# The EMA similarity as two columns of the key buffer, earlier weight transfers, and nine normalisations on GpSimd

### What is the reference?

```python
def attn(x, ema_out):                       # x is layernormed
    out = gelu(x)
    out_norm = normalize(out)               # rows, l2
    ema_sim = einsum('btd,d->bt', out_norm, normalize(ema_out))
    sim_mat = einsum('btd,bsd->bts', out_norm, out_norm)
    seq_sim = max(where(s < t, sim_mat, -2.0), axis=-1)
    seq_sim = where(has_past, seq_sim, ema_sim)
    familiarity = w_seq * seq_sim + (1 - w_seq) * ema_sim
    return out * (1 - alpha + alpha * exp(-tau * familiarity))[..., None]

def ffn(x, weight, gate_w, lora_U, lora_V): # x is layernormed
    gate = softmax(x @ gate_w.T)
    base = x @ weight.T
    t = einsum('nh,erh->ner', x, lora_U)
    return base + einsum('ne,eor,ner->no', gate, lora_V, t) / 16

x = x + attn(layernorm(x), ...)
x = x + ffn(layernorm(x), ...)
```

### What does the change do?

The EMA vector, normalised, is written as two columns (the same one twice) in front of the keys in `kT`, and every key moves by two columns. For the 12 slots with m % 4 != 3 the first step of half 0 begins at column 0, so that its bank holds the EMA similarity in its first column; its maximum is taken from column 2 on, and the bank is taken again only after `ema_column` has read it. The four other slots keep the matmul of one column. The weights' transfers move to the head of GpSimd's list, the base weights first, behind the landing of the first x tile. `NORM` gives nine normalisations to GpSimd (none before), `EVAC` and `ZEVAC` are dealt out anew, and the lists of all engines are reordered.

```diff
-NORM = "DDDDDAAAAAADDADAAAADAADDDADAAADA"
-EVAC = "DAADDADDDADAAADADAADAAADDDDAAADA"
-ZEVAC = "AAAAADADDDADADD"
+NORM = "PDDDDADPADAPDPAPAAAPAAPAPPDADDDD"
+EVAC = "DDDADADADADDADDDADAADDAAAADAAADD"
+ZEVAC = "AADDADAAAAAADAA"
...
+def with_ema(m):
+
+    return m % 4 != 3
...
-    kT = sb("kT", [128, NCHUNK, T], BF16)
+    kT = sb("kT", [128, NCHUNK, 2 + T], BF16)
...
+    def key_columns(m, i, s):
+        w = step_width(m, i)
+        if s == 0 and with_ema(m):
+            return 512 * i, w + (2 if i == NSTEP[m] - 1 else 0)
+        return 2 + 2048 * s + 512 * i, w
+
+    ema_unit = {2 * QF[m]: m for m in range(NP) if with_ema(m)}
...
-        def weights():
+        def gate_weights():
             e.dma_start(ugb[:, :, :], ugd.rearrange("(c q) o -> q c o", q=128)).then_inc(d_ug, 16)
+
+        def base_weights():
+            e.wait_ge(d_xm[0], 16)
             e.dma_start(wTb[:, :, :], wtd.rearrange("(c q) o -> q c o", q=128)).then_inc(d_w, 16)
+
+        def lora_weights():
             e.dma_start(vPb[:, :], vpd).then_inc(d_vp, 16)
...
-        constants(); var1(0, 0); ema_norm(); rstd1(0, 0); shift1(0, 0); weights(); var1(0, 1)
-        floor1(0, 0); rstd1(0, 1); var1(1, 0); inverse1(0, 0); shift1(0, 1); rstd1(1, 0); var1(1, 1)
...
+        base_weights(); gate_weights(); var1(0, 0); lora_weights(); rstd1(0, 0); var1(0, 1)
+        shift1(0, 0); constants(); rstd1(0, 1); var1(1, 0); ema_norm(); rstd1(1, 0); shift1(0, 1)
+        floor1(0, 0); shift1(1, 0); inverse1(0, 0); var1(1, 1); normalise(0, 0); rstd1(1, 1); var1(2, 0)
...
-            with_ema = s == 0 and i == min(1, NSTEP[m] - 1)
-            if with_ema and m >= 1:
-                e.wait_ge(q_ecol, m)
+            ema_alone = s == 0 and i == min(1, NSTEP[m] - 1) and not with_ema(m)
+            if ema_alone and m >= 4:
+                e.wait_ge(q_ecol, m - 3)
             if n >= 3:
                 e.wait_ge(q_red, n - 2)
+            if n - 3 in ema_unit:
+                e.wait_ge(q_ecol, ema_unit[n - 3] + 1)
+            query = 2 + 128 * m
             for c in range(NCHUNK):
-                mm = e.matmul(psq[:, n % 3, 0:w], kT[:, c, 128 * m:128 * m + 128],
-                              kT[:, c, 2048 * s + 512 * i:2048 * s + 512 * i + w], start=(c == 0),
-                              stop=(c == NCHUNK - 1 and not last), skip_group_check=True)
-                if with_ema:
-                    em = e.matmul(psm[:, 0:1], kT[:, c, 128 * m:128 * m + 128], emaf[:, c:c + 1],
+                mm = e.matmul(psq[:, n % 3, 0:w], kT[:, c, query:query + 128], kT[:, c, col:col + w],
+                              start=(c == 0), stop=(c == NCHUNK - 1 and not last), skip_group_check=True)
+                if ema_alone:
+                    em = e.matmul(psm[:, 0:1], kT[:, c, query:query + 128], kT[:, c, 0:1],
                                   start=(c == 0), stop=(c == NCHUNK - 1), skip_group_check=True)
...
-            e.reduce_max(cmax[:, m, 2 * i + s:2 * i + s + 1], psq[:, n % 3, 0:w], axis=AX.X).then_inc(q_red, 1)
+            first = 2 if n in ema_unit else 0
+            e.reduce_max(cmax[:, m, 2 * i + s:2 * i + s + 1], psq[:, n % 3, first:w], axis=AX.X).then_inc(q_red, 1)
...
-        stats(0, 0); ema_square(); moments(0, 0); ema_sum(); scalars(); stats(0, 1); ema_keys()
-        moments(0, 1); stats(1, 0); moments(1, 0); stats(1, 1); moments(1, 1); normalise(0, 0)
-        stats(2, 0); key_evac(0, 0); moments(2, 0); stats(2, 1); step_max(0, 0, 0); ema_column(0)
...
+        stats(0, 0); moments(0, 0); stats(0, 1); moments(0, 1); ema_square(); stats(1, 0); ema_sum()
+        moments(1, 0); stats(1, 1); scalars(); ema_keys(); moments(1, 1); stats(2, 0); stats(2, 1)
+        moments(2, 0); moments(2, 1); stats(3, 0); key_evac(0, 0); moments(3, 0); normalise(0, 1)
...
```

More of the change, by code:

```diff
@@ new lines, in pool_program @@
+        rstd1(2, 1); inverse1(1, 0); shift1(2, 1); floor1(1, 1); var(3); inverse1(1, 1); rstd(3)
+        shift(3); floor1(2, 0); inverse1(2, 0); floor1(2, 1); inverse1(2, 1); gate_exp(0); var(4)
+        rstd(4); shift(4); floor(3); inverse(3); h_var(0); normalise(3, 1); h_rstd(0); gate_exp(1)
+        h_shift(0); floor(4); inverse(4); gate_exp(2); var(5); rstd(5); shift(5); h_var(1)
+        softmax_exp(0); h_rstd(1); h_shift(1); floor(5); h_var(2); inverse(5); h_rstd(2)
+        normalise(5, 1); h_shift(2); var(6); gate_exp(3); rstd(6); shift(6); softmax_exp(1); h_var(3)
@@ new lines, in pool_program @@
+        floor(6); h_rstd(3); inverse(6); h_shift(3); normalise(6, 1); var(7); rstd(7); shift(7)
+        softmax_exp(2); gate_exp(4); floor(7); inverse(7); h_var(4); normalise(7, 1); h_rstd(4); var(8)
+        h_shift(4); rstd(8); shift(8); gate_exp(5); softmax_exp(3); var(9); floor(8); rstd(9)
+        inverse(8); shift(9); h_var(5); h_rstd(5); h_shift(5); softmax_exp(4); gate_exp(6); var(10)
+        rstd(10); gate_exp(7); shift(10); floor(9); inverse(9); normalise(9, 1); h_var(6); h_rstd(6)
@@ new lines, in pool_program @@
+        h_shift(6); floor(10); inverse(10); h_var(7); softmax_exp(5); h_rstd(7); h_shift(7); var(11)
+        rstd(11); shift(11); var(12); rstd(12); shift(12); floor(11); inverse(11); gate_exp(8)
+        normalise(11, 0); softmax_exp(6); var(13); rstd(13); floor(12); shift(13); inverse(12); h_var(8)
+        normalise(12, 0); h_rstd(8); normalise(12, 1); h_shift(8); var(14); gate_exp(9); rstd(14)
+        floor(13); shift(14); inverse(13); softmax_exp(7); h_var(9); h_rstd(9); h_shift(9); var(15)
@@ new lines, in pool_program @@
+        rstd(15); gate_exp(10); shift(15); floor(14); inverse(14); h_var(10); h_rstd(10); h_shift(10)
+        softmax_exp(8); lines(); gate_exp(11); softmax_exp(9); floor(15); inverse(15); h_var(11)
+        h_rstd(11); h_shift(11); gate_exp(12); softmax_exp(10); h_var(12); h_rstd(12); h_shift(12)
+        softmax_exp(11); gate_exp(13); h_var(13); h_rstd(13); h_shift(13); softmax_exp(12); gate_exp(14)
+        softmax_exp(13); h_var(14); h_rstd(14); h_shift(14); softmax_exp(14); h_rstd(15); h_shift(15)
@@ L506, in pe_program @@
[L506 to L511, removed]
@@ new lines, in pe_program @@
+        key_transposes(4, 1); similarity(4, 0, 0); similarity(4, 0, 1); gated_transpose(0)
+        z_transposes(1); similarity(4, 1, 0); lora_out(0); similarity(4, 1, 1); key_transposes(5, 0)
+        lora_gate(1); base(1); key_transposes(5, 1); similarity(5, 0, 0); z_transposes(2)
+        similarity(5, 0, 1); gated_transpose(1); similarity(5, 1, 0); lora_gate(2); lora_out(1)
+        key_transposes(6, 0); similarity(5, 1, 1); key_transposes(6, 1); similarity(6, 0, 0)
+        z_transposes(3); base(2); similarity(6, 0, 1); gated_transpose(2); similarity(6, 1, 0)
@@ new lines, in pe_program @@
+        key_transposes(7, 0); lora_gate(3); lora_out(2); similarity(6, 1, 1); key_transposes(7, 1)
+        similarity(7, 0, 0); z_transposes(4); base(3); similarity(7, 0, 1); gated_transpose(3)
+        similarity(7, 1, 0); lora_gate(4); lora_out(3); key_transposes(8, 0); similarity(7, 1, 1)
+        base(4); key_transposes(8, 1); gated_transpose(4); similarity(8, 0, 0); z_transposes(5)
+        lora_out(4); similarity(8, 0, 1); similarity(8, 1, 0); key_transposes(9, 0); lora_gate(5)
+        similarity(8, 1, 1); similarity(8, 2, 0); key_transposes(9, 1); base(5); key_transposes(10, 0)
@@ new lines, in pe_program @@
+        similarity(8, 2, 1); similarity(9, 0, 0); key_transposes(10, 1); gated_transpose(5)
+        similarity(9, 0, 1); z_transposes(6); lora_out(5); similarity(9, 1, 0); lora_gate(6)
+        z_transposes(7); similarity(9, 1, 1); base(6); key_transposes(11, 0); similarity(9, 2, 0)
+        similarity(9, 2, 1); similarity(10, 0, 0); key_transposes(11, 1); gated_transpose(6)
+        similarity(10, 0, 1); similarity(10, 1, 0); key_transposes(12, 0); lora_out(6); lora_gate(7)
+        similarity(10, 1, 1); key_transposes(12, 1); similarity(10, 2, 0); similarity(10, 2, 1)
@@ new lines, in pe_program @@
+        key_transposes(13, 0); base(7); key_transposes(13, 1); gated_transpose(7); similarity(11, 0, 0)
+        similarity(11, 0, 1); z_transposes(8); lora_out(7); similarity(11, 1, 0); lora_gate(8)
+        key_transposes(14, 0); similarity(11, 1, 1); key_transposes(14, 1); similarity(11, 2, 0)
+        z_transposes(9); similarity(11, 2, 1); gated_transpose(8); z_transposes(10)
+        similarity(12, 0, 0); lora_gate(9); similarity(12, 0, 1); similarity(12, 1, 0)
+        similarity(12, 1, 1); similarity(12, 2, 0); similarity(12, 2, 1); similarity(12, 3, 0); base(8)
@@ new lines, in pe_program @@
+        gated_transpose(9); similarity(12, 3, 1); lora_out(8); similarity(13, 0, 0)
+        key_transposes(15, 0); lora_gate(10); similarity(13, 0, 1); key_transposes(15, 1)
+        similarity(13, 1, 0); z_transposes(11); similarity(13, 1, 1); base(9); gated_transpose(10)
+        similarity(13, 2, 0); lora_out(9); similarity(13, 2, 1); lora_gate(11); similarity(13, 3, 0)
```

(150 more changed lines are left out.)

130 lines of the change are left out of this document (18 added, 112 removed).

### Where does the old version spend its time?

One profiled execution on the slowest core, in us unless ns is written; L12 is line 12 of the kernel. 1 busy time (PEld: TensorE's weight loads), 2 busy tenths in 40 slices (PEclk: granted clock), 3 DMA queues, 4 the chain that ended last, 5 costly groups with the idle time before them and its releaser, 6 DMA issues.

```text
span 259.0 us, 5514 instructions; the slowest of 8 cores (255.5 to 259.0 us)
## 1 busy us (share of the span) xinstructions
PE 222.9 (86%) x1618; PEld 127.0 (49%) x1618; DVE 194.6 (75%) x454; ACT 142.1 (55%) x181; POOL 106.1 (41%) x205
## 2 busy tenths in 40 slices
PE   0002478799999999999999999999999999999993
PEld 0002365456575655555655555555564545544441
DVE  0487888999899989999999975967747554484742
ACT  2049898897799899794953529497130110001030
POOL 0396745555756545545273631434122402201400
PEclk9999997999999999999999999999999999999999
DMA  4799999400535712912602020202000101120033
GB/s 113 258 343 178 232 251 244 107 4 38 208 108 221 246 79 84 329 80 82 245 1 84 1 84 0 85 0 84 0 3 0 81 30 54 81 84 0 0 121 127
DMA packets 10174, 28.27 MB, mean 109 GB/s; under 512 B 2720, under 2 KB 2720, under 8 KB 10144
## 3 DMA queue, kind: packets, MB, share of 16 engines
q1 hardware_dynamic: 7632, 25.27, 27.2%
q0 software_dynamic: 2224, 2.64, 7.2%
q10 hardware_dynamic: 288, 0.01, 0.1%
HBM read 22.16 MB, written 8.39 MB: 118 GB/s over the span
## 4 chain that ended last, share of the span: by engine, by line
PE 81%; issue 6%; DMA 3%; DVE 3%; POOL 3%; ACT 1%; DVEq 1%; ACTq 0%; POOLq 0%
PE psq L417 45%; PE psb L459 19%; PE ptr L392 5%; DMA emacb<-emac 3%; PE psf L442 3%; PE ptr L399 2%; PE psb L473 2%; PE psb L493 1%; PE psq L459 1%; PE psq L426 1%; DVE kT L595 1%; DVE st L579 1%; DVE st L578 0%; POOL inv L270 0%; POOL ugb L246 0%
## 5 line engine op out<-in xcount | busy, mean ns | idle before, releaser
L417 PE MATMUL psq<-kT 128*128 128x512 bf16 (+3 forms) x640 | 133.4, 353 | 3.1 <-ACT kT L836 1.8
L417 PEld LDWEIGHTS psq<-kT 128*128 128x128 bf16 x640 | 60.4, 100 | 55.7 <-issue 4.9
L606 DVE TENSOR_REDUCE cmax<-psq 128x1 f32<-128x512 f32 (+3 forms) x80 | 48.2, 604 | 25.7 <-PE psq L417 17.4
L459 PE MATMUL psb<-wTb,z2T 128*128 128x512 bf16 x224 | 50.6, 379 | 0.0
L320 POOL TENSOR_TENSOR lexp<-cE,lsub 128x8 f32<-128x8 f32 x15 | 25.4, 1696 | 51.4 <-DVE lsub L667 51.2
L392 PE MATMUL ptr<-identb,ktok 128*128 128x128 bf16 x256 | 21.4, 232 | 16.9 <-DVE ktok L589 11.0
L459 PEld LDWEIGHTS psb<-wTb,z2T 128*128 128x128 bf16 x224 | 21.4, 98 | 23.5
L815 ACT ACTIVATE gm<-xm,nb,rs 128x1024 f32<-128x1024 f32 x15 | 18.5, 1236 | 22.8 <-DMA y<-gm 10.6
L392 PEld LDWEIGHTS ptr<-identb,ktok 128*128 128x128 bf16 x256 | 17.6, 104 | 21.5 <-issue 18.0
L855 ACT ACTIVATE tgTb<-psf 128x128 bf16<-128x128 f32 x16 | 4.4, 274 | 40.7 <-PE psf L464 40.7
L848 ACT ACTIVATE z2tok<-gm,hnb,hrs 128x1024 bf16<-128x1024 f32 x15 | 18.5, 1234 | 10.9 <-POOL hnb L313 10.9
(11 more groups left out here) (119 smaller groups left out, 314.5 us busy)
## 6 DMA issues: line engine op xcount, KB each, us to landing
xm<-x SPq DMA_DIRECT2D x16, 512.0 KB, 7.5
xo<-x SPq DMA_DIRECT2D x16, 512.0 KB, 8.2
y<-gm SPq DMA_DIRECT2D x15, 512.0 KB, 2.7
wTb<-wt POOLq DMA_DIRECT2D x1, 2048.0 KB, 34.0
y<-gm SPq DMA_DIRECT2D x2, 256.0 KB, 2.1
ugb<-ug POOLq DMA_DIRECT2D x1, 272.0 KB, 13.0
vPb<-vp POOLq DMA_DIRECT2D x1, 256.0 KB, 34.5
identb<-ident SPq DMA_DIRECT2D x1, 32.0 KB, 9.6
```

The source lines that it names most:

```text
L417: mm = e.matmul(psq[:, n % 3, 0:w], kT[:, c, 128 * m:128 * m + 128], kT[:, c, 2048 * s + 512 * i:2048 * s + 512 * i + w], start=(c == 0), ...
L459: e.matmul(ps[:, o, :], z2T[:, m % 2, c, :], wTb[:, c, 512 * o:512 * o + 512], start=(c == 0), stop=False, skip_group_check=True)
L606: e.reduce_max(cmax[:, m, 2 * i + s:2 * i + s + 1], psq[:, n % 3, 0:w], axis=AX.X).then_inc(q_red, 1)
```

### How long did it take before?

| | before |
|---|---|
| time, median of 3 runs (lowest to highest) | 260.77 us (260.0 to 261.47) |
| profiled execution: its time / span of its slowest core | 260.52 us / 259.0 us |
| busy: TensorE, weight loads, VectorE, ScalarE, GpSimd | 222.9, 127.0, 194.6, 142.1, 106.1 us |
| matmul `psm<-emaf,kT` (one column), L421 | x128, 173 ns each |
| normalisation `ktok<-gm,inv` on VectorE, L589 / on ScalarE, L830 | 743 ns / 1148 ns |
| powers `lexp` on GpSimd, 128x8, L320 | 1696 ns |
| `wTb<-wt` (2048 KB), issue to landing | 34.0 us |

### What happened to the run time?

The edit cost 2.1% of the run time.

| | time, median | before, same chip | ratio (95% interval) |
|---|---|---|---|
| the change | 266.20 us (265.08 to 267.63) | 260.69 us | 1.0213 (1.0147 to 1.0280) |

The change is slower by 5.5 us. The profiled execution took 267.08 us, the span of its slowest core is 265.3 us (core 3).

The account below looks back on a forecast made before the run. Until about 60 us the feeding chain (statistics, gelu, squares, normalisation, key copy) was taken to bound the kernel, then TensorE, full in 100 to 140 us. Sum: 260.8 - 2.5 - 2.5 = 255.8 us, range 251.5 to 260.

Parts of the forecast that it names:

- the one on the head: Head: moments ahead of EMA work save ScalarE about 5 us; early weights and later key copy count against it; 2.5 counted.
- The collision: Head, from about 7 us: 2 MB of weights share the DMA engines with the x tiles, counted against the 5 us gain.
- late first gelu: Head: first gelu could start only at 13.40 us, VectorE standing 2.37 us for the EMA vector; this should mostly go.
- ScalarE's second wait: Head, after the first gelu: ScalarE stood another 2.99 us; with first-tile moments ahead of EMA work it should mostly go.
- The EMA columns: TensorE: 96 of 128 one-column matmuls removed at 24 ns each, 2.3 us, perhaps 3; 2.5 us in the sum.
- The strongest way to the other side: Slow GpSimd normalisations delay powers, x tiles land late behind weights, TensorE waits some 5 us more: 263 us; slower 0.12.

### Why was the prediction wrong?

The prediction was 255.8 us, faster by 5, from two gains of 2.5 us each, one from 96 small matmuls that TensorE no longer executes and one from shorter waits at the head of the kernel; measured were 266.20 us, slower by 5.5 (ratio 1.0213, interval 1.0147 to 1.0280).

**The main cause: the base weights' transfer, brought forward by 6 us.** It was issued at 8.53 us instead of 14.66, and shared the DMA engines with the x tiles that the head needed next. From 10 to 20 us the x tiles got 159 GB/s, for 287 before. VectorE took up the third tile at 24.78 us instead of 18.64, after a wait of 7.74 us for its transfer, and the eighth transfer of x stood 22.18 us in the chain of waits that ends with the kernel's last instruction. With the weights put back behind the first tile's shift, and everything else of the change kept, the kernel took 257.61 us: 8.6 us less. With the early weights alone, in the kernel before, it took 268.44 us for 261.22: 7.2 us more. With only the 2048 KB of base weights put back it took 257.68 us, so the cost is that transfer, and not the time GpSimd spends issuing the two others at the head. Across the cores the spans ran from 257.6 to 265.3 us with the early weights and from 253.5 to 255.8 with the late ones: the slowest core lost most. Whether the transfer's bytes or its packets' turns count was not parted.

**The step that failed** is the one on the head: "2 MB of weights now share the DMA engines with the x tiles ... I count 2.5 us of the 5". The collision was seen and priced at about half of a 5 us gain; it cost 8.6 us and the whole gain with it. The page of before had a first price: the DMA engines were full, at 7 to 9 tenths, in six of the seven slices to 45 us, so 2 MB put in front of the x tiles could only come out of them. The first 20 us of before moved 238 GB/s; at that rate the 2048 KB that land are an estimated 8.8 us. That this is so near 8.6 is in part luck: the same weights cost 7.2 us in the old lists, and bytes are not all of it. From 20 to 30 us, by the packets of the changed kernel's trace, those of the weights took 5.7 us of the 16 engines' time for 89 GB/s, and those of the x tiles 4.7 us for 159 GB/s. The trace of before also had the other half: the weights landed at 14.66 + 34.0 = 48.7 us, and the first matmul that needs them started at 53.0, so an earlier landing could bring nothing.

**A gain near the other 2.5 us was there, but not from the waits that were counted.** The prediction put the late first gelu and ScalarE's second wait of 2.99 us down to the EMA work in VectorE's list, and expected both to go. The change with late weights (257.61 us) is 2.0 us faster than the EMA columns alone (259.61 us), and by 60 us TensorE has been busy 31.9 us there for 30.0, on the average of the eight cores, so the gain lies in that stretch. But in that run the first gelu starts at 11.1 us in the median core, for 12.0 before, and the second wait is 3.49 us, longer than before. That wait follows the place of the weights in GpSimd's list, with the EMA work out of the way each time: 0.64 us with all three transfers issued ahead of the first powers, 1.92 with the base weights behind them, 3.49 with all three behind. So the step had the second wait's cause wrong, and its nearness in size is luck. What the 2.0 us come from, the normalisations on GpSimd, the new order of the lists or the earlier first gelu, was not parted.

**The EMA columns were right in kind and counted half too large.** 96 matmuls at 24 ns were counted as 2.3 to 3 us, and 2.5 in the sum; alone in the kernel before they gave 1.6 us (261.22 to 259.61, ratio interval 0.9928 to 0.9961). 24 of the 96 belong to slots 0 to 2, which are compared before TensorE is full, where its time is not what the end waits for; 72 at 24 ns are 1.7 us. That reading fits, but no run took those slots by themselves. Another is that TensorE now waits for its banks until VectorE has read the EMA column: from 60 to 100 us it was busy 39.2 us with the columns and 39.5 before, on the average of the cores. The two were not parted.

**The strongest way to the other side was named and taken for too unlikely**, at a chance of 0.12 for slower: x tiles landing late behind the weights, with GpSimd slow at the normalisations. The first half happened. The second is true and is not what made the loss: a normalisation took 1.89 us on GpSimd for 0.74 on VectorE, and with all nine still there and the weights late the kernel ran in 257.61 us.

**A long wait of the bottleneck engine was not the loss.** In the changed kernel TensorE stood 11.83 us ahead of its first similarity, because the copy of its keys stood in VectorE's list behind the statistics of a late tile. With the lists reordered so that nothing ready stood behind a late tile, that similarity started at 19.47 us instead of 32.81, and the kernel took 266.79 us, no less than with the change as it was. TensorE only waited 8.34 us at the next place instead.

### What carries over to other kernels?

While the DMA engines are full, a large load that is issued early takes their time from the loads that the next engines wait for: here 5 us in one issue were worth 8.6 us. Put it behind those loads, only as early as its first reader needs it, and compare its landing with that reader's start before moving it. A term that is seen in the profile wants a number before it is netted against a gain: bytes divided by the rate that the stretch moves gave 8.8 us here as a first estimate, where 8.6 and 7.2 were measured. When a wait is put down to one engine's work, look also at what its releaser was doing: the second wait of ScalarE went with GpSimd's issuing. And follow the chain of waits to the transfer at its root: the longest wait of the main engine may be only where the delay shows.

### What did the runs show of the hardware?

A normalisation on VectorE waited for one on GpSimd. In the changed kernel two of VectorE's twelve normalisations began while GpSimd ran one, and took 1.55 and 1.86 us instead of 0.70 to 0.75; both ended 0.55 us after GpSimd's. With the weights late it happened twice again, with 1.75 and 1.86 us. Timeline of the changed kernel:

```profile
48.96 1.89 POOL L346 TENSOR_TENSOR ktok<-go,inv 128x1024 bf16<-128x1024 f32 x1
49.14 0.68 DVE L604 BATCH_NORM_STATS2 st<-xm 128x6 f32<-128x512 f32 x1
...
49.85 1.55 DVE L614 TENSOR_SCALAR ktok<-gm,inv 128x1024 bf16<-128x1024 f32 x1
```

The statistics that began under the same GpSimd instruction took their usual 0.68 us. So moving work to GpSimd is not free for VectorE where a normalisation meets another. The Trainium skill ("SBUF — State Buffer", section "SBUF: two separate sides") describes a port pair that GpSimd shares with some of VectorE's instructions, and that the one which starts first holds to its end; the trace agrees, with VectorE's instruction ending 51.40 - 50.85 = 0.55 us after GpSimd's.
